# Last self attention: row sums in the values' matmuls, division in token order, masks on GpSimd, both maxima ahead of the shift

**Profile.** One profiled execution on the slowest core, in us unless ns is written; L12 is line 12 of the kernel. 1 busy time (PEld: TensorE's weight loads), 2 busy tenths in 40 slices (PEclk: granted clock), 3 DMA queues, 4 the chain that ended last, 5 costly groups with the idle time before them and its releaser, 6 DMA issues. The chain is left out here.

```text
span 2188.7 us, 42598 instructions
## 1 busy us (share of the span) xinstructions
PE 1851.7 (85%) x16084; PEld 1444.6 (66%) x16084; DVE 1219.6 (56%) x3036; ACT 988.1 (45%) x2360; POOL 691.2 (32%) x635
## 2 busy tenths in 40 slices
PE   7888875999499999499999995998587776999994
PEld 6676765676278898367777764665454554788884
DVE  3666654675446455255555554565565664447774
ACT  5556532443145444355555452443233332346663
POOL 2333334774322332323333232111111111144443
PEclk9999987997589999699999997998798998999998
DMA  2000002000352533500000002000103002933334
GB/s 64 11 11 21 11 11 71 11 21 16 112 174 90 154 97 106 160 1 11 11 11 11 11 6 68 4 28 16 52 16 113 31 11 75 320 103 50 53 52 99
DMA packets 97873, 125.56 MB, mean 57 GB/s; under 512 B 8554, under 2 KB 84794, under 8 KB 97642
## 3 DMA queue, kind: packets, MB, share of 16 engines
q1 hardware_dynamic: 84378, 105.07, 14.5%
q0 software_dynamic: 13296, 17.77, 4.6%
HBM read 85.02 MB, written 39.89 MB: 57 GB/s over the span
## 5 line engine op out<-in xcount | busy, mean ns | idle before, releaser
L1841 POOL TENSOR_TENSOR L1a_probs<-L1a_probs,L1a_rinv 128x1024 f32<-128x1024 f32 x64 | 121.2, 1894 | 269.3 <-DVE L1a_rinv L2156 269.3
L1838 POOL TENSOR_TENSOR L0a_probs<-L0a_probs,L0a_rinv 128x256 f32<-128x256 f32 (+1 forms) x128 | 103.1, 826 | 189.5 <-DVE L0a_rinv L2156 189.5
L2148 DVE CUSTOM_DVE_ANT_0 L1a_sbias<-L1a_psS,L1a_bias 128x256 f32<-128x256 f32 x256 | 93.2, 420 | 108.2 <-PE L1a_psS L1949 108.2
L2101 ACT ACTIVATE L1a_probs<-L1a_sbias,L1a_nmx 128x256 f32<-128x256 f32 x256 | 126.5, 497 | 46.7 <-DVE L1a_nmx L2148 46.7
L1443 ACT ACTIVATE L1s_pT<-L1s_psK 128x1024 f32<-128x1024 f32 x64 | 65.6, 1026 | 143.2 <-PE L1s_psK L1346 143.2
L2101 ACT ACTIVATE L0a_probs<-L0a_sbias,L0a_nmx 128x128 f32<-128x128 f32 (+1 forms) x256 | 112.8, 443 | 28.9 <-DVE L0a_nmx L2148 28.9
L2828 POOL DMA_INDIRECT moe_sums<-moe_y,moe_xg x39 | 81.7, 2095 | 136.6 <-DVE moe_y L3127 124.0
L2412 POOL DMA_INDIRECT ec_sums<-ec_yk,ec_token_at x32 | 59.0, 1845 | 190.4 <-ACT ec_yk L2533 185.5
L2598 DVE TENSOR_TENSOR ec_h<-ec_sg,ec_psU 128x512 f32<-128x512 f32 x64 | 43.9, 687 | 120.0 <-ACT ec_sg L2520 120.0
L2906 PE MATMUL moe_psY<-moe_wts,moe_hT 128*128 (+1 forms) x440 | 104.0, 379 | 0.8 <-ACT moe_hT L2973 0.8
L2445 PE MATMUL ec_psG<-ec_xs,ec_wt 128*128 128x512 f32 x384 | 99.3, 395 | 2.1 <-issue 2.1
(11 more groups left out here) (534 smaller groups left out, 5107.3 us busy)
## 6 DMA issues: line engine op xcount, KB each, us to landing
shelf<-in_L_ffn_w_gate SPq DMA_DIRECT2D x8, 1024.0 KB, 9.1
shelf<-in_L_ffn_w_up SPq DMA_DIRECT2D x8, 1024.0 KB, 13.0
ec_wd<-in_L_ffn_w_down SPq DMA_DIRECT2D x8, 1024.0 KB, 6.2
moe_rows<-blank SPq DMA_DIRECT2D x1, 5070.0 KB, 19.1
moe_xg<-moe_rows SPq DMA_DIRECT2D x39, 130.0 KB, 2.1
moe_wts<-in_L_ffn_e_gate SPq DMA_DIRECT2D x8, 512.0 KB, 10.0
moe_wts<-in_L_ffn_e_up SPq DMA_DIRECT2D x8, 512.0 KB, 9.8
moe_wts<-in_L_ffn_e_down SPq DMA_DIRECT2D x8, 512.0 KB, 10.2
```

The lines of the kernel that those rows point to most:

```text
L1838: last = pool.tensor_tensor(v, v, bcast(rinv[:, r, :, t], 2, KEYS[t]), ALU.mult)
L1841: last = pool.tensor_tensor(v, v, bcast(rinv[:, r, :, :].rearrange("p h t -> p (h t)"), 2, S), ALU.mult)
L2101: ins = act.activation(probs[:, r, j, at], sbias[:, g % 2, j, at], ACT.Exp, bias=nmx[:, r, j, t:t + 1], scale=-1.0, accum_out=sums[:, r, j ...
L2148: last = dve.tensor_tensor_reduce(out=sbias[:, g % 2, j, at], in0=psS[:, slot + j, at], in1=added, scale=-1.0, scalar=LARGE, op0=ALU.add, ...
```

**Timings so far.**

| what | value |
|---|---|
| median of three runs | 2191.8 us |
| profiled execution, its own time | 2190.47 us |
| span in that profile | 2188.7 us |
| mean granted TensorE clock, share of full speed | 0.92 |
| this stage's steady part, 1691 to 1724 us: TensorE, VectorE, ScalarE, GpSimd busy | 26.35, 20.68, 12.74, 3.83 of 33 us |
| the same, 1559 to 1592 us | 23.91, 20.75, 10.98, 5.11 of 33 us |

**Computes.**

```python
h = rmsnorm(X, norm1_w)
q = (h @ wq).reshape(B, S, N_HEADS, D_HEAD)
k = (h @ wk).reshape(B, S, N_HEADS, D_HEAD)
v = (h @ wv).reshape(B, S, N_HEADS, D_HEAD)
scores = jnp.einsum('bshd,bthd->bhst', q, k) * scale
attn = jax.nn.softmax(scores, axis=-1)
ctx = jnp.einsum('bhst,bthd->bshd', attn, v).reshape(B, S, d)
X = X + ctx @ wo
h2 = rmsnorm(X, norm2_w).reshape(B * S, d)
```

**Patch.** The values' matrices carry ones beside the 16 channels, so one group of matmuls gives values and row sums; the even and the odd step use different halves of psO. ScalarE copies psO, TensorE transposes it, VectorE divides by token, and TensorE transposes the quotient back. The query masks and the last normalization go to GpSimd; out_low goes from GpSimd to VectorE. The maxima are turned into a bank of psS instead of psF; the second maximum of a step stands before the shift. The output projection moves half a step later.

```diff
-        PLAN = {(0, 0): (("xT", 1),), (0, 1): (("qk", 1, 0),), (1, 1): (("qk", 1, 1),),
-                (2, 0): (("out", -1),), (3, 0): (("v", 1),)}
+        PLAN = {(0, 0): ("xT",), (0, 1): ("qk", 0), (1, 1): ("qk", 1), (2, 1): ("out",), (3, 1): ("v",)}
...
-            def out_low(o):
-                pool.wait_ge(o_high, o + 1)
-                pool.tensor_tensor(oT[:, 1, o % 2, :], oN[:, o % 2, :], oT[:, 0, o % 2, :], ALU.subtract).then_inc(o_low, 1)
...
                 for par in range(2):
-                    pool.tensor_scalar(km[:, b % 2, o, par, :], kl[:, o, :], others[:, par:par + 1], one[:, par:par + 1],
+                    pool.tensor_scalar(qs[:, b % 2, o, 1, par, :], qkl[:, o, 0, :], keep[:, par:par + 1], None, ALU.mult)\
+                        .then_inc(k_marked, 1)
+                    pool.tensor_scalar(km[:, b % 2, o, par, :], qkl[:, o, 1, :], others[:, par:par + 1], one[:, par:par + 1],
                                        ALU.mult, ALU.add).then_inc(k_marked, 1)
-            def root(b):
+            def finish(b):
+                wait_taken(pool, ("out",), b)
+                if b:
+                    pool.wait_ge(x_stored, 32 * b)
+                pool.tensor_tensor(base[:], y[:], xb[:, b % RX, :, :], ALU.add).then_inc(base_ready, 1)
                 pool.wait_ge(rs_asked, b + 1)
                 pool.tensor_tensor(rstd[:], rstd[:], minus_half[:], ALU.pow).then_inc(rs_done, 1)
+                pool.wait_ge(rs_done, b + 1)
+                pool.wait_ge(norm2_in, 16)
+                for t in range(TT):
+                    pool.tensor_scalar(xn[:, t, :], y[:, t, :], rstd[:, t:t + 1], None, ALU.mult).then_inc(y_scaled, 1)
+                pool.wait_ge(y_scaled, 2 * b + 2)
+                pool.tensor_tensor(xn[:], xn[:], bcast(norm2[:], 1, TT), ALU.mult).then_inc(x_ready, 1)
...
+            def turn_top(n):
+                pe.wait_ge(s_max[0], n + 1)
+                pe.wait_ge(s_max[1], n + 1)
+                for t in range(TT):
+                    last = pe.transpose(psS[:, 2, t * P:(t + 1) * P], top[:, n % 2, t, :], ident[:])
+                last.then_inc(top_ready, 1)
+
+            def turn_values(o):
+                pe.wait_ge(o_copied, o + 1)
+                for r in range(2):
+                    for t in range(TT):
+                        last = pe.transpose(psO[:, r * S + t * P:r * S + (t + 1) * P],
+                                            oE[:, r * S + t * P:r * S + (t + 1) * P], ident[:])
+                last.then_inc(o_turned, 1)
+
+            def turn_back(o):
+                pe.wait_ge(o_norm, o + 1)
+                for t in range(TT):
+                    last = pe.transpose(psO[:, S + t * P:S + (t + 1) * P],
+                                        oM[:, 4 * t:4 * t + 4, :, :].rearrange("p j r d -> p (j r d)"), ident[:])
+                last.then_inc(o_back, 1)
...
-                        pe.matmul(psO[32 * j:32 * j + 32, 0:S],
-                                  vs[:, b % RV, kt, h2, 2 * par:2 * par + 2, :].rearrange("p a e -> p (a e)"),
-                                  pT[:, n % 2, j, kt * S:(kt + 1) * S], start=(par + kt == 0), stop=False)
-
-            def row_sums(n):
...
+                        last = pe.matmul(psO[32 * j:32 * j + 32, par * S:(par + 1) * S],
+                                         vs[:, b % RV, kt, h2, 2 * par:2 * par + 2, :].rearrange("p a e -> p (a e)"),
+                                         pT[:, n % 2, j, kt * S:(kt + 1) * S], start=(kt == 0), stop=(kt == TT - 1))
...
                 turned_beside_scores(n, 0)
+                if n:
+                    values(n - 1)
                 for what, b in slot(n, 0):
                     item(what, b)
-                if n:
-                    values(n - 1)
+                if n % 2 == 1 and n >= 3:
+                    turn_back((n - 3) // 2)
+                turned_beside_scores(n, 1)
                 if n + 1 < N:
-                    item(("top",), n + 1)
-                turned_beside_scores(n, 1)
-                if n:
-                    row_sums(n - 1)
+                    turn_top(n + 1)
+                if n % 2 == 0 and n >= 2:
+                    turn_values(n // 2 - 1)
                 for what, b in slot(n, 1):
                     item(what, b)
...
+            def copy_values(o):
+                act.wait_ge(v_done, 2 * o + 2)
+                if o:
+                    act.wait_ge(o_turned, o)
+                act.activation(oE[:], psO[:], ACT.Copy).then_inc(o_copied, 1)
...
             def out_norm(o):
-                dve.wait_ge(r_ready, 2 * o + 2)
-                dve.reciprocal(rinv[:, o % 2, :], psO[:, S:2 * S]).then_inc(r_inverse, 1)
...
-                dve.tensor_tensor(oN[:, o % 2, :], psO[:, 0:S], rinv[:, o % 2, :], ALU.mult).then_inc(o_norm, 1)
+                dve.wait_ge(o_turned, o + 1)
...
+                turned = [psO[:, r * S:(r + 1) * S].rearrange("p (t j e) -> p (t j) e", t=TT, j=4) for r in range(2)]
+                for r in range(2):
+                    dve.reciprocal(rinv[:, r, :], turned[r][:, :, HD * (1 - r)]).then_inc(r_inverse, 1)
+                dve.wait_ge(r_inverse, 2 * o + 2)
+                for r in range(2):
+                    last = dve.tensor_tensor(oM[:, :, r, :], turned[r][:, :, HD * r:HD * (r + 1)], bcast(rinv[:, r, :], 2, HD),
+                                             ALU.mult)
+                last.then_inc(o_norm, 1)
+
+            def out_low(o):
+                dve.wait_ge(o_high, o + 1)
+                dve.tensor_tensor(oT[:, 1, o % 2, :], psO[:, S:2 * S], oT[:, 0, o % 2, :], ALU.subtract).then_inc(o_low, 1)
...
                 if n + 1 < N:
                     row_max(n + 1, 1)
+                if b + 1 < B and st in (1, 2):
+                    take(("qk", st - 1), b + 1)
+                if st == 3 and b:
+                    take(("out",), b - 1)
                 for what, at in slot(n, 0):
-                    if what[0] != "v":
-                        take(what, at)
+                    take(what, at)
+                if n + 2 < N:
+                    row_max(n + 2, 0)
                 if n + 1 < N:
                     shift(n + 1)
-                if n + 2 < N:
-                    row_max(n + 2, 0)
-                if st % 2 == 0 and n >= 2:
+                if n % 2 == 0 and n >= 2:
                     out_norm(n // 2 - 1)
+                if n % 2 == 1 and n >= 3:
+                    out_low((n - 3) // 2)
                 if st == 3 and b:
-                    finish(b - 1)
-                for what, at in slot(n, 1):
-                    take(what, at)
-                if st == 2 and b:
                     spread_rows(b - 1)
```

More of the change, by code:

```diff
@@ L1096, in self_stage @@
         wo = sb("wo", [P, 2, KD, D], F32R)
-        half = sb("half", [P, 2])
+        keep = sb("keep", [P, 2])
         one = sb("one", [P, 2])
@@ L1100, in self_stage @@
         qs = sb("qs", [P, 2, 2, 2, 2, S], F32R)
-        kh = sb("kh", [P, 2, 2, S], F32R)
-        kl = sb("kl", [P, 2, S])
+        qkh = sb("qkh", [P, 2, 2, 2, S], F32R)
+        qkl = sb("qkl", [P, 2, 2, S])
         km = sb("km", [P, 2, 2, 2, S], F32R)
@@ L1107, in self_stage @@
         pT = sb("pT", [P, 2, 4, TT * S])
-        ones = sb("ones", [P, 2, 2, HD])
-        rinv = sb("rinv", [P, 2, S])
-        oN = sb("oN", [P, 2, S])
+        oE = sb("oE", [P, 2 * S])
+        rinv = sb("rinv", [P, 2, TT * 4])
+        oM = sb("oM", [P, TT * 4, 2, HD])
         oT = sb("oT", [P, 2, KD, S], F32R)
@@ L1135, in self_stage @@
         item_ready, item_high, item_taken, v_taken = sem("item_ready"), sem("item_high"), sem("item_taken"), sem("v_taken")
-        k_marked = sem("k_marked")
+        k_marked, q_kept, top_ready = sem("k_marked"), sem("q_kept"), sem("top_ready")
         s_ready = [sem(f"s_ready{pair}") for pair in range(2)]
@@ L1140, in self_stage @@
         k_ready, p_exp = sem("k_ready"), sem("p_exp")
-        r_ready, r_inverse, o_norm, o_high, o_low = sem("r_ready"), sem("r_inverse"), sem("o_norm"), sem("o_high"), sem("o_low")
+        v_done, o_copied, o_turned, r_inverse = sem("v_done"), sem("o_copied"), sem("o_turned"), sem("r_inverse")
+        o_norm, o_back, o_high, o_low = sem("o_norm"), sem("o_back"), sem("o_high"), sem("o_low")
         ln_step, rs_asked, rs_done = sem("ln_step"), sem("rs_asked"), sem("rs_done")
@@ L1144, in self_stage @@
         x_ready, x_stored = sem("x_ready"), sem("x_stored")
-        rows_blank = sem("rows_blank")
+        rows_blank, base_ready, y_scaled = sem("rows_blank"), sem("base_ready"), sem("y_scaled")
         block = ctx.enter_context(nc.Block())
@@ L1150, in self_stage @@
         FRONT_HOMES = {("qk", 1): psK[:, 0, :], ("v",): psO[:]}
-        PLAN = {(0, 0): (("xT", 1),), (0, 1): (("qk", 1, 0),), (1, 1): (("qk", 1, 1),),
-                (2, 0): (("out", -1),), (3, 0): (("v", 1),)}
+        PLAN = {(0, 0): ("xT",), (0, 1): ("qk", 0), (1, 1): ("qk", 1), (2, 1): ("out",), (3, 1): ("v",)}
```

(145 more changed lines are left out.)

**Forecast.** Waits in TensorE's fixed order were taken to set the pace, with TensorE's own work next. The terms 27 + 10 + 18 + 12 - 13 - 3 gave 51 us saved, or 2141 us, between 2120 and 2168.

**After the run.** New time over old: 0.9553, so faster.

| | before | after |
|---|---|---|
| median | 2192.9 us (4 runs) | 2093.6 us (4 runs, 2091.4 to 2096.0) |
| ratio, 95% interval | 1 | 0.9553, 0.9528 to 0.9579 |
| span in the profile | 2188.7 us | 2089.7 us |

A forecast was written before the change was run, and what follows sets the result against it.

The forecast's parts named there:

- The projection's wait: Before the output projection: TensorE waits for out_low behind GpSimd's power; moving out_low and the projection returns about 27 us.
- the slow matmuls behind it: Output projection's twelve matmuls and the values after its wait: slow stretch of 1.5 us a block, some 10 us in all.
- the turning of the maxima: TensorE's 22.3 us wait for VectorE's maxima: turning them after the next scores was counted as 12 us gained.
- the shift behind a second maximum: On VectorE, the shift stands behind a second maximum of 1.23 us, mostly covered: some 13 us lost in all.
- Row sums against six transposes: On TensorE, a pair of steps loses 2.14 us of row sums, gains six transposes: 18 us saved over 16 pairs.
- The tail: At the stage's end, the last block ends in five GpSimd operations: about 3 us more.
- The strongest way to end slower: Shift's delay stays bare, plus late masks from GpSimd: 62 us cost, about 2203 us; slower by over 0.5% had chance 0.04.

**Why the prediction came out 47 us short.**

The prediction named the direction and the places, gave 2141 us, and the kernel took 2093.6. The main cause of the measured gain is that TensorE, the busiest engine of this stage, lost most of its waits: in the steady stretch its idle time fell from 64.2 to 12.5 us, and it went from working 76% of the time to 93% (199.96 of 264.2 us, 158.84 of 171.3). Its work fell by 41 us as well. Three parts of the change carry the gain, the scheduling most of all:

- **Scheduling, 40 to 43 us.** Moving only the low part and the turning of the maxima in the kernel before gave 2147.9 us; the stretch shrank by 44.6 us.
- **Work taken off VectorE and out of the shared tile, with the projection half a step later, about 28 us.** With masks, base and normalization on GpSimd besides, one wide subtraction in place of three narrow operations for queries and keys, and the later projection, but the old division, the kernel took 2120.4 us; the stretch shrank by another 27.1 us.
- **Row sums with the values and division by token, 27 to 30 us.** This is the rest to 2093.6; 21.2 us of it lie in the stretch.

Step by step:

*The projection's wait (27 us forecast) and the slow matmuls behind it (10 us).* The cause was right: GpSimd held the low part behind a power that waited for VectorE's statistics. In the kernel after, where the projection also stands half a step later, no wait is left ahead of it in the stretch. With the low part and the power swapped and nothing else, the 22.8 us of waits vanished, but the kernel gained 20 to 23 us and not 37, because the projection then waited 9.1 us for the shared tile. The Trainium skill (PSUM — Partial Sum Buffer, Engine vs sequencer instructions) says that ScalarE's, VectorE's and GpSimd's queues are strictly first in, first out. The trace agrees: ScalarE had written the high part that the low part needs by 1680.62 us, yet GpSimd ran the power at 1689.90 us, after 8.05 us of waiting, and the low part right behind it at 1690.56 us.

*The step that failed most: the turning of the maxima (12 us gained) against the shift behind a second maximum (13 us lost).* Netted to minus one, this was wrong by more than 20 us. That reordering alone, in the kernel before, gave 22 to 25 us. TensorE's wait for the maxima fell by 17.6 us, that for the shared tile by 5.5 us, its busy time by 7.2 us, and the feared delay of the shift cost 5.4 us, not 13; in the kernel after it is 3.7 us. The cover is better than I priced it: after the change TensorE has transposes and a projection of 1.7 us to do in the second half of a step, while VectorE takes 1.6 us for maximum and shift. In the kernel after, undoing the order costs 11 to 13 us by the times and 6.6 us in the stretch, so it matters less once VectorE is lighter.

*Row sums against six transposes (18 us).* The mechanism held and the size is near: putting the old division back adds 22.5 us to TensorE's busy time, 21.2 us to the stretch and 27 to 30 us to the whole.

*A second step that failed is one that the sum doesn't have.* Masks, base and normalization leave VectorE in the diff, and the reading of queries and keys shrinks from three operations each on ScalarE and VectorE to one each ahead of the release of the shared tile; the sum gave none of it a price and no reason for that, though VectorE was busy 65% of the steady stretch. But the three largest waits left after the scheduling moves, 29.5 us together, were all for VectorE; in the longest single one, 4.0 us, maximum and shift stood in its queue behind an operation that waited for a store. The second part above, with every matmul kept, brought TensorE's idle time from 34.1 to 11.2 us. The later projection, which the forecast's 27 us include, belongs to that part, and its share was not measured alone. The swap and the second part gave 48 us together against 37 forecast, so about 11 us have no term.

*The clock.* I counted 10 us for matmuls slowed behind one wait. Behind that wait the clock was low, as the granted clock (third number from the end) before, in and after the twelve slow matmuls shows in the kernel before:

```profile
1680.00:1686.80 6.80, 5.06 (x82) 3.69 (x78) 3.43 (x5) 2.52 (x6) 1.09 (x2) 1.00 1.09 333
1691.38:1694.21 2.83, 2.83 (x13) 2.61 (x13) 0.00 (x0) 0.00 (x0) 0.98 (x2) 0.50 0.03 7
1696.02:1700.00 3.98, 3.71 (x73) 2.65 (x70) 3.01 (x3) 1.29 (x2) 0.00 (x0) 1.00 0.00 0
```

But swapping the low part and the power took only 2.9 us off TensorE's busy time: the projection and the values gained 7.0 us at their place, and other matmuls lost most of that again. With the same matmuls but all waits shortened (the kernel after with the old division) TensorE was busy 181.3 us in place of 200.0, at a granted clock of 0.97 in place of 0.90. So 18.7 of the 41 us are the same matmuls done faster, and 22.5 are the exchange of row sums for transposes. The output projection's, for example, went from 396 ns each to 289. A wait removed is paid back twice where it had let the clock fall.

*The tail (3 us lost).* It did not appear: from the last scores to the end of the last normalization it is 22.3 us after and 24.0 before.

*The strongest way to end slower*, bare shifts and late masks for 62 us, showed 3.7 and 2.6 us of waits.

Added up in this order by the ratios, the 47 us that the forecast lacks are about 21 for the maxima, 12 for the row sums, 11 without a term and 3 for the tail. The order matters, as the maxima show, and the stretch shows only 21.2 us of the row sums' gain, 3 more than forecast.

**What to carry to other kernels.**

Where the busiest engine works in a fixed order and still idles a quarter of the time, price every operation that leaves an engine it waits for, also one that is busy only two thirds of the time: what counts is what stands ahead of the awaited answer in that queue. Put independent work between a request and its answer; here that gave 22 to 25 us. Then clear the answering queue: one operation put ahead of another on GpSimd gave 20 to 23 us, and work moved off VectorE, together with a later projection, 28. A wait for a store did less harm in the queue whose answers were less urgent: 3.93 us of it on VectorE held TensorE 3.98 us, 10.11 us on GpSimd held it 1.33. With the idle time gone, saved matmuls counted nearly in full: 22.5 us less TensorE work made the stage 21.2 us shorter.

**What the hardware showed that I had not expected.**

GpSimd's operations with fewer arithmetic steps can be slower. A multiplication by one scalar per partition over 128x256 elements took 924 ns, and a multiplication and addition with two scalars over the same shape 548 ns. The lines of the kernel after (count, busy us, mean ns, then the idle time before them):

```profile
L1228 POOL TENSOR_SCALAR L1s_qs<-L1s_qkl,L1s_keep 128x256 fp32r<-128x256 f32 x30 | 27.7, 924 | 42.3 <-DVE L1s_qkl L1574 42.3
L1230 POOL TENSOR_SCALAR L1s_km<-L1s_qkl,L1s_others,L1s_one 128x256 fp32r<-128x256 f32 x30 | 16.4, 548 | 0.0
...
L1238 POOL TENSOR_TENSOR L1s_base<-L1s_y,L1s_xb 128x512 f32<-128x512 f32 x6 | 7.7, 1283 | 21.9 <-DVE L1s_y L1580 11.8 <-DMA x_after<-L1s_xn 10.1
```

The addition of 128x512 elements takes 1283 ns on GpSimd, and it took 682 ns on VectorE before. The Trainium skill (GPSIMD Engine Reference, Elementwise — side-by-side cycle accounting) puts GpSimd at 1.96 times VectorE for such an addition at 2048 elements; here, at 512 elements per partition, the ratio is 1.88. VectorE's reciprocal costs four times a product: 1748 ns against 424 for 128x256, and 178 ns for 128x8.
